# First gating layer in two halves of tokens, statistics and remainder earlier in a step, gating rows normalised on ScalarE

### Which function is being tuned?

```
# x (32, 128, 512), ctx (32, 128, 128), float32; 32 query heads, 8 key/value heads of size 16
x = x + tanh(g_xattn) * attention(layernorm(x), ctx, ctx)      # softmax(q k / 4) v, 4 query heads share a k/v head
z = layernorm(x)                                               # the "gating rows", also the experts' input
logits = tanh(z @ Wg1.T) @ Wg2.T                               # 8 experts, best 2, softmax of the two
out = sum over the two experts of score * (silu(z @ Wup + bup) @ Wdown + bdown)
x = x + tanh(g_ffn) * out
```

### What does the change do?

Six things are changed, all in the first stage:

- the first gating layer is computed for 64 tokens after the first weighted sum and for the other 64 after the second, into the second quarter of bank_c, and its tanh moves to the start of the next step;
- VectorE's statistics of the queries move from the gap before maxima(2) to the gap before maxima(0), with two buffers for their results;
- GpSimd subtracts the weights' remainder (w_lo) first in the next step, and computes the queries' factor ahead of the rows' factor;
- the normalising of the gating rows moves from VectorE to ScalarE, as scale and bias, and GpSimd computes the bias (shift_o);
- the difference of the two best logits is a tensor_scalar in place of a tensor_tensor;
- the semaphores and the hand-over to the second stage follow.

```diff
 # GpSimd, in a step
+                if valid(b1):
+                    pool.wait_ge(w_hi_done, b1 + 1)
+                    g.tensor_tensor(w_lo[:, bass.ds(b1 * WCHUNK, WCHUNK)], wst[:, :],
+                                    w_hi[:, bass.ds(b1 * WCHUNK, WCHUNK)].bitcast(F32),
+                                    ALU.subtract).then_inc(w_lo_done, 1)
                 if valid(b5):
                     ...
                     g.tensor_tensor(x_res[p5_][:, :], x_res[p5_][:, :], z[q5][:, :], ALU.add).then_inc(res_done, 1)
+                if valid(b0):
+                    pool.wait_ge(n_mv, b0 + 1)
+                    wait(pool, n_done, b0 - 1)
+                    wait(pool, n_rs, b0)
+                    g.tensor_tensor(ve_n[:, :], mv_n[p0_][:, 1:2], eps[:, :], ALU.add).then_inc(n_ve, 1)
+                    pool.wait_ge(n_ve, b0 + 1)
+                    g.tensor_tensor(rs_n[p0_][:, :], ve_n[:, :], minus_half[:, :], ALU.pow).then_inc(n_rs, 1)
                     ...
                     g.tensor_tensor(rs_o[:, :], ve_o[:, :], minus_half[:, :], ALU.pow).then_inc(o_rs, 1)
-                if valid(b0):
-                    ...
-                    g.tensor_tensor(rs_n[:, :], ve_n[:, :], minus_half[:, :], ALU.pow).then_inc(n_rs, 1)
-                    pool.wait_ge(w_hi_done, b0 + 1)
-                    g.tensor_tensor(w_lo[:, bass.ds(b0 * WCHUNK, WCHUNK)], wst[:, :],
-                                    ...
+                    pool.wait_ge(o_rs, b5 + 1)
+                    g.tensor_scalar(shift_o[:, :], mv_o[:, 0:1], rs_o[:, 0:1], -1.0, ALU.mult,
+                                    ALU.mult).then_inc(o_shift, 1)
 # ScalarE
-                a.activation(th_sb[:, :], bank_c[0:E, 0:S], ACT.Tanh).then_inc(th_done, 1)
+                a.activation(th_sb[:, :], bank_c[0:E, S:2 * S], ACT.Tanh).then_inc(th_done, 1)
+            def finished_rows(b, q, p):
+                act.wait_ge(o_shift, b + 1)
+                a.activation(z[q][:, :], x_res[p][:, :], ACT.Identity, bias=shift_o[:, 0:1],
+                             scale=rs_o[:, 0:1]).then_inc(z_done, 1)
+                if valid(b7):
+                    gate_tanh(b7)
+                if valid(b6):
+                    finished_rows(b6, q6, p6_)
                 if valid(b4):
                     exps(b4, 1, 0)
                     ...
-                if valid(b6):
-                    gate_tanh(b6)
 # VectorE
-                v.tensor_tensor(gap_all[:, bass.ds(b, 1)], top8[:, 1:2], top8[:, 0:1],
+                v.tensor_scalar(gap_all[:, bass.ds(b, 1)], top8[:, 1:2], top8[:, 0:1], None,
                                 ALU.subtract).then_inc(gap_done, 1)
-                if valid(b6):
-                    finished_rows(b6, q6, p6_)
+                if valid(b0):
+                    ...
+                    v.bn_stats(st_n[:, :], x_in[p0_][:, :]).then_inc(n_stats, 1)
+                    dve.wait_ge(n_stats, b0 + 1)
+                    v.bn_aggr(mv_n[p0_][:, :], st_n[:, :]).then_inc(n_mv, 1)
                 if valid(b2):
                     maxima(0)
                 ...
-                if valid(b0):
-                    ...
-                    v.bn_stats(st_n[:, :], x_in[p0_][:, :]).then_inc(n_stats, 1)
                 if valid(b7):
                     both_masks(b7, p7_)
-                if valid(b0):
-                    dve.wait_ge(n_stats, b0 + 1)
-                    v.bn_aggr(mv_n[:, :], st_n[:, :]).then_inc(n_mv, 1)
                 if valid(b2):
                     maxima(2)
 # TensorE
-            def gate_first(b):
+            def gate_first(b, half):
                 ...
+                tokens = slice(half * S // 2, (half + 1) * S // 2)
                 for c in range(DC):
-                    last = t_.matmul(bank_c[0:E, 0:S], wg1[:, c * E:(c + 1) * E], z_t[:, P * c:P * c + P],
-                                     start=(c == 0), stop=(c == DC - 1))
-                last.then_inc(lg1_done, 1)
+                    last = t_.matmul(bank_c[0:E, S:2 * S][:, tokens], wg1[:, c * E:(c + 1) * E],
+                                     z_t[:, P * c:P * c + P][:, tokens], start=(c == 0), stop=(c == DC - 1))
+                if half == 1:
+                    last.then_inc(lg1_done, 1)
                     ...
                     weighted_sum(b4, r4, 0)
                 if valid(b6):
-                    gate_first(b6)
+                    gate_first(b6, 0)
                 scores(2)
                 ...
                     weighted_sum(b4, r4, 1)
+                if valid(b6):
+                    if valid(b1):
+                        pe.wait_ge(kt_copied, 2 * b1 + 2)
+                    gate_first(b6, 1)
```

More of the change, by code:

```diff
@@ L181, in block_kernel @@
         st_n = sb("st_n", [P, 6], F32, p1)
-        mv_n = sb("mv_n", [P, 2], F32, p1)
+        mv_n = [sb(f"mv_n{i}", [P, 2], F32, p1) for i in range(2)]
         ve_n = sb("ve_n", [P, 1], F32, p1)
-        rs_n = sb("rs_n", [P, 1], F32, p1)
+        rs_n = [sb(f"rs_n{i}", [P, 1], F32, p1) for i in range(2)]
         st_o = sb("st_o", [P, 6], F32, p1)
@@ L188, in block_kernel @@
         rs_o = sb("rs_o", [P, 1], F32, p1)
+        shift_o = sb("shift_o", [P, 1], F32, p1)
         minus_half = sb("minus_half", [P, 1], F32, p1)
@@ L268, in block_kernel @@
         res_stored = [sem(f"res_stored{i}") for i in range(2)]
-        o_stats, o_mv, o_ve, o_rs, z_done = (sem(n) for n in ("o_stats", "o_mv", "o_ve", "o_rs", "z_done"))
+        o_stats, o_mv, o_ve, o_rs, o_shift, z_done = (
+            sem(n) for n in ("o_stats", "o_mv", "o_ve", "o_rs", "o_shift", "z_done"))
         zt_done, zt_copied, lg1_done, th_done, lg2_done, lg_copied = (
@@ L638, in step @@
             def step(s, u):
-                b0 = s - O_LOAD
+                b0, p0_ = s - O_LOAD, (u - O_LOAD) % 2
+                b1 = s - O_NORM
                 b5, p5_, q5 = s - O_GATE, (u - O_GATE) % 2, (u - O_GATE) % RING
                 b7, q7 = s - O_SLOT, (u - O_SLOT) % RING
+                if valid(b1):
[3 more added lines that the diff above has]
+                                    ALU.subtract).then_inc(w_lo_done, 1)
                 if valid(b5):
@@ L645, in step @@
                     g.tensor_tensor(x_res[p5_][:, :], x_res[p5_][:, :], z[q5][:, :], ALU.add).then_inc(res_done, 1)
+                if valid(b0):
[5 more added lines that the diff above has]
+                    g.tensor_tensor(rs_n[p0_][:, :], ve_n[:, :], minus_half[:, :], ALU.pow).then_inc(n_rs, 1)
+                if valid(b5):
                     if TAB0 <= s < TAB0 + 11:
@@ L652, in step @@
                     pool.wait_ge(o_ve, b5 + 1)
+                    wait(pool, z_done, b5)
                     g.tensor_tensor(rs_o[:, :], ve_o[:, :], minus_half[:, :], ALU.pow).then_inc(o_rs, 1)
-                if valid(b0):
[L655 to L658, removed]
-                    g.tensor_tensor(rs_n[:, :], ve_n[:, :], minus_half[:, :], ALU.pow).then_inc(n_rs, 1)
-                    pool.wait_ge(w_hi_done, b0 + 1)
-                    g.tensor_tensor(w_lo[:, bass.ds(b0 * WCHUNK, WCHUNK)], wst[:, :],
-                                    w_hi[:, bass.ds(b0 * WCHUNK, WCHUNK)].bitcast(F32),
-                                    ALU.subtract).then_inc(w_lo_done, 1)
+                    pool.wait_ge(o_rs, b5 + 1)
+                    g.tensor_scalar(shift_o[:, :], mv_o[:, 0:1], rs_o[:, 0:1], -1.0, ALU.mult,
+                                    ALU.mult).then_inc(o_shift, 1)
                 if valid(b7):
@@ L750, in step @@
                 b4 = s - O_OUT
-                b6 = s - O_ROUTE
+                b6, p6_, q6 = s - O_ROUTE, (u - O_ROUTE) % 2, (u - O_ROUTE) % RING
+                b7 = s - O_SLOT
                 def exps(b, half, i):
@@ L854, in tile_step @@
                                  scale=coef[1][:, m:m + 1]).then_inc(scaled, 1)
+            b = B - 1
+            gate_tanh(b - 2)
+            finished_rows(b - 1, (b - 1) % RING, (b - 1) % 2)
             gate_rows(B - 2)
@@ L863, in _ @@
             tile_rows(1)
+            finished_rows(b, b % RING, b % 2)
             gate_rows(B - 1)
@@ L976, in choices_out @@
                 v.tensor_copy(idxf[:, :], idx8[:, 0:2]).then_inc(idxf_done, 1)
[L978 to L982, removed]
             def masks(b, p):
@@ L1018, in step @@
                     v.tensor_tensor(lo, src, hi, ALU.subtract).then_inc(nm_lo, 1)
-                if valid(b6):
-                    finished_rows(b6, q6, p6_)
+                if valid(b0):
+                    dve.wait_ge(x_loaded[p0_], ring2(b0, p0_))
+                    wait(dve, n_mv, b0)
+                    v.bn_stats(st_n[:, :], x_in[p0_][:, :]).then_inc(n_stats, 1)
+                    dve.wait_ge(n_stats, b0 + 1)
+                    v.bn_aggr(mv_n[p0_][:, :], st_n[:, :]).then_inc(n_mv, 1)
                 if valid(b2):
@@ L1035, in step @@
                                     x_in[p1_][:, :].rearrange("s (k g d) -> s k g d", g=G, d=HD),
```

(44 more changed lines are left out.)

### What did one profiled run look like?

The page is one execution under the profiler, slowest core; times in us unless marked ns, Lnnn a source line. Parts: engine busy times, 40 slices in busy tenths (PEclk is TensorE's granted clock), DMA queues, the critical chain, the costliest instruction groups (busy, mean ns, idle before and its releaser), DMA issues.

```text
span 671.6 us, 16703 instructions
## 1 busy us (share of the span) xinstructions
PE 620.8 (92%) x5138; PEld 437.9 (65%) x5138; DVE 539.0 (80%) x1456; ACT 379.9 (57%) x692; POOL 357.5 (53%) x539
## 2 busy tenths in 40 slices
PE   7989999999999999999999988999999999989980
PEld 3445656555555555555555476889998988878860
DVE  3578999999999999999997475667777878867774
ACT  2367777777777777777776523333335454444430
POOL 5214465656565656666665547870044657555553
PEclk9999999999999999999999989999999999999995
DMA  3223445453445353545433677445676999999887
GB/s 106 72 66 104 137 128 175 125 176 127 168 134 172 124 177 120 176 123 175 125 121 111 205 268 268 155 158 171 213 262 203 326 354 351 335 305 344 301 293 264
DMA packets 65044, 129.56 MB, mean 193 GB/s; under 512 B 8641, under 2 KB 12737, under 8 KB 64705
## 3 DMA queue, kind: packets, MB, share of 16 engines
q1 hardware_dynamic: 45072, 78.40, 35.4%
q0 software_dynamic: 10368, 33.56, 15.1%
q10 hardware_dynamic: 9520, 16.54, 7.5%
HBM read 74.20 MB, written 54.26 MB: 191 GB/s over the span
## 4 chain that ended last, share of the span: by engine, by line
PE 56%; DVE 32%; DMA 5%; issue 3%; POOL 1%; SPq 1%; ACT 1%; DVEq 0%; POOLq 0%
DVE nmax L1008 16%; PE s_ps L1299 9%; PE st_ps L1322 5%; PE st_ps L1427 5%; PE st_ps L1429 4%; PE st_ps L1428 4%; DMA expert_out<-y_sb 4%; PE s_ps L1408 4%; DVE junk L943 3%; PE bank_b L1260 3%; DVE st_n L1053 2%; DVE st_o L1043 2%; PE bank_c L1266 2%; PE bank_a L1440 2%; PE bank_a L1439 2%
## 5 line engine op out<-in xcount | busy, mean ns | idle before, releaser
L1008 DVE TENSOR_REDUCE nmax<-s_ps 128x8 f32<-128x1024 f32 x128 | 155.5, 1215 | 33.3 <-PE s_ps L1299 33.2
L759 ACT ACTIVATE probs<-st_ps 128x1024 f32<-128x1024 f32 x128 | 131.2, 1025 | 78.7 <-PE st_ps L1330 78.7
L1299 PE MATMUL s_ps<-k_t,q_t 32*128 32x256 f32 x1024 | 144.9, 399 | 17.3 <-DVE nmax L1008 15.4
L1322 PE MATMUL st_ps<-q_t,k_t 32*128 32x512 f32 x512 | 144.3, 639 | 0.8 <-ACT probs L759 0.5
L1299 PEld LDWEIGHTS s_ps<-k_t,q_t 32*128 32x128 f32 x1024 | 89.7, 184 | 68.5 <-issue 46.1
L701 POOL DMA_INDIRECT y<-expert_out,rows_all x64 | 62.9, 983 | 58.5 <-DMA expert_out<-y_sb 40.6
L1427 PE MATMUL st_ps<-w_hi,zh 128*128 x284 | 86.0, 303 | 1.2 <-DVE zl L1101 1.2
L645 POOL TENSOR_TENSOR x_res<-x_res,z 128x512 f32<-128x512 f32 x32 | 45.3, 1416 | 68.6 <-DVE z L900 68.6
L1428 PE MATMUL st_ps<-w_lo,zh 128*128 x284 | 80.0, 282 | 0.0
L1429 PE MATMUL st_ps<-w_hi,zl 128*128 x284 | 80.0, 282 | 0.0
L838 ACT ACTIVATE t_sb<-u_sb 128x256 f32<-128x256 f32 x71 | 29.7, 418 | 77.2 <-DVE u_sb L1111 77.2
(11 more groups left out here) (193 smaller groups left out, 1425.0 us busy)
## 6 DMA issues: line engine op xcount, KB each, us to landing
expert_out<-y_sb SPq DMA_DIRECT2D x71, 256.0 KB
z_s<-slots ACTq DMA_DIRECT2D x63, 256.0 KB, 4.2
x_in<-in_x SPq DMA_DIRECT2D x32, 256.0 KB, 2.8
wst<-in_w SPq DMA_DIRECT2D x32, 256.0 KB, 4.0
x_res<-in_x SPq DMA_DIRECT2D x32, 256.0 KB, 3.2
x_scratch<-x_res SPq DMA_DIRECT2D x32, 256.0 KB, 2.0
r_in<-x_scratch SPq DMA_DIRECT2D x32, 256.0 KB, 5.5
out<-r_in SPq DMA_DIRECT2D x32, 256.0 KB, 4.9
```

The lines of the kernel that those rows point to most:

```text
L759: a.activation(out, st_ps[:, :].rearrange("t (k n) -> t k n", k=2), ACT.Exp, scale=HD ** -0.5).then_inc(exp_done[half], 1)
L1008: v.tensor_reduce(out, s_ps[:, :].rearrange("s (r g c t) -> s r g c t", r=2, g=2, c=2), X_AXIS, ALU.max, negate=True).then_inc(max_done, 1)
L1299: last = t_.matmul(s_ps[:, HALF * rr + 2 * P * gg:HALF * rr + 2 * P * (gg + 1)], q_t[r2][row:row + ROWS32, P * g_:P * (g_ + 1)], k_t[r2][r ...
L1322: t_.matmul(st_ps[:, HALF * rr:HALF * (rr + 1)], k_t[r][row:row + ROWS32, P * i:P * (i + 1)], q_t[r][row:row + ROWS32, :], start=True, sto ...
```

### How long did it take before?

| | before |
|---|---|
| median time | 672.39 us |
| the profiled execution's own time | 673.55 us |
| its span in the trace | 671.6 us |
| TensorE busy, share of the span | 620.8 us, 92% |
| VectorE busy | 539.0 us, 80% |
| ScalarE busy | 379.9 us, 57% |
| GpSimd busy | 357.5 us, 53% |
| TensorE busy between 100 and 200 us | 95.52 us |
| VectorE busy between 100 and 200 us | 94.90 us |
| ScalarE busy between 100 and 200 us | 75.58 us |
| GpSimd busy between 100 and 200 us | 57.94 us |
| granted clock between 100 and 390 us | 1.00 |
| wst load (256 KB), issue to landing, median | 4.0 us |

### What happened to the run time?

New time over old: 1.0209, so slower.

| | before | after |
|---|---|---|
| median time | 672.75 us (4 runs) | 687.42 us (4 runs) |
| the profiled execution's own time | 673.55 us | 686.27 us |
| its span | 671.6 us | 684.5 us |
| start of the last maximum of the first stage | 364.35 us | 378.35 us |

The changed kernel is slower: the ratio after to before is 1.0209, with a 95% interval of 1.0168 to 1.0249. The last maximum comes 14.0 us later, out of a span 12.9 us longer, so the whole loss lies in the first stage.

What follows compares the result with a forecast made beforehand. The attention stage's 26 steps of 11.09 us were taken as bound by TensorE and VectorE handing over one score buffer; 0.5 to 0.6 us less each gave 13 to 16, taken as 14 us: 658.5 us, range 653 to 667.

Steps and rivals of the forecast that it cites:

- The step that failed: Before the last maximum: the slot sum's 0.83 us beside GpSimd's remainder need not delay that maximum once the remainder moves.
- The way to slower that was named: Attention steps: late staging buffer delays weights, ScalarE stalls, 0.7 us added in each of 26 steps; 676 us, slower 0.06.
- The chance of 0.06 for slower: Whole kernel: chance given to a slower result, against 0.87 for faster by over 0.3% and 0.07 for within 0.3%.
- The milder rival: Gating layer in the attention stage: halves cost 0.7 us each, leaving about 6 us of gain; no chance of its own.
- the 14 us: Attention stage: total gain taken from 13 to 16 us over 26 steps, as first and last steps gain less.
- The gain of a step, 0.5 to 0.6 us: Attention stage: each step of 11.09 us should lose this much, in about 26 steps.
- the halves of the gating layer: Before the third scores: half the tokens take about 0.5 us, so those scores start 0.5 us earlier.
- The idle time of 0.44 us before the first scores: TensorE's wait for a maximum, 0.44 us a step, should hold nearly all of the second gating half.
- VectorE's was not counted by itself: VectorE loses query statistics in the third-scores gap and the gating rows' normalising; the statistics fit there; no separate size.
- ScalarE's load: ScalarE in each step: about 0.6 us more work, covered by its 2.2 us wait for scores.

### Why was the prediction wrong?

The forecast was 658.5 us against 672.75 before; the kernel took 687.42 us.

**The main cause.** Putting the weights' remainder (w_lo) first in a step places this GpSimd subtraction (1.28 us) directly behind the two scatters of finished rows, at the moment when VectorE computes the low part of the row maxima into nm_parts by a small subtraction. That instruction then took about 2.13 us in place of 0.30 us, ending within 0.2 us of the remainder, in 18 steps (in one of them 1.94 us). It stands ahead of the first of the four score maxima of a step and of TensorE's transposes of its result, so such a step takes about 12.15 us in place of 10.60 us. Seventeen such steps, and the last full one at 11.37 us, add up to 27 us. With the remainder made to wait for the subtraction, and nothing else altered, the last maximum of the first stage came at 352.05 us in place of 378.35 us, and the kernel took 661.15 us. With the remainder put back it took 663.91 us. With that one move made in the kernel before, it took 703.06 us.

**The step that failed** is the term that the sum doesn't have: a cost of the remainder at its new place. The prediction said "with the remainder moved, the last maximum need not come later", and left it there. For the slot sum, a small VectorE instruction ahead of the last maximum, it had read that it was stretched to 0.83 us beside the remainder, and that was right: it took about 0.10 us once the remainder was gone and about 1.0 us with it put back. But an instruction that holds another holds whatever stands beside it at its new place too. The neighbours there could be read in the trace of the kernel before: the nm_parts subtraction ran from 255.63 to 255.93 and the second scatter started at 255.87. A slot sum shorter by about 0.7 us brings the scatters forward past the start of the subtraction (from 0.24 us behind it to 0.30 us ahead of it), and the moved remainder follows them. The runs showed up to 1.83 us more on the subtraction and 1.55 us more a step, where the prediction had put nothing.

**The way to slower that was named** was another one: a late staging buffer and ScalarE waiting for weights. It isn't what happened: in the changed kernel ScalarE waited 0.2 us for them between 100 and 330 us. Such waits do appear in the kernels with shorter steps: 2.5 us in three waits with the remainder held back by the added wait, where one of them made a step of 11.33 us, and 5.7 us in eight with the remainder where it was, so they aren't owed to its new place alone. The chance of 0.06 for slower was too low, as only this way to it had been priced. The milder rival, halves of the gating layer that cost 0.7 us each, was also mis-summed by its own figures: 0.2 us more at each half in 26 steps is about 10 us, which leaves about 4 us of the 14 us and not 6 us.

**The gain of a step, 0.5 to 0.6 us, was about right** where nothing is held: 11.09 us became 10.60 to 10.62 us between two steps of the changed kernel without a hold, and 10.60 us with the remainder waiting. That kernel was 12.1 us faster than before (4 to 14 us by its interval), against 14 us forecast for the change.

**Its parts were mis-sized.** The prediction let the halves of the gating layer bring 0.5 us a step, with nearly all of the second half in idle time. With the collision out of the way, the whole layer in one piece gave 10.77 us a step and the halves 10.60 us: 0.42 us came at the third scores, 0.26 us went back in the rest of the step. The idle time of 0.44 us before the first scores, in which the second half was to be hidden, was only 0.24 us once VectorE had less to do: the two gains drew on the same idle time. That the total came out near the forecast is in part luck, since this part was too large and VectorE's was not counted by itself. The larger part, 0.32 us (11.09 to 10.77), came with the layer still whole: VectorE is rid of normalising the gating rows, its query statistics lie where that stood, and the slot sum isn't held. With the slot sum held again, and the halves in place, the step was 0.17 us longer (10.77 us). How these three share the 0.32 us wasn't tried further.

**ScalarE's load** was no hindrance. It takes 0.80 us for the gating rows and not the estimated 0.6 us, and the kernel at 661.15 us carries that too.

A rule bears on this. The Trainium skill, page "SBUF — State Buffer", section "Who interferes with whom", says that a VectorE instruction with two SBUF inputs contends with a GpSimd instruction that reads SBUF, since its second input comes through a shared read interface, and that issue order decides who blocks. On what contends the traces agree: the nm_parts subtraction (2.13 us) and the slot sum (0.83 and 0.99 us) read two SBUF tensors and end within 0.2 us of the remainder, while the maxima, which read PSUM, keep their 1.2 us. On the order they agree for the slot sum, which starts 0.46 us behind the remainder (252.75 against 252.29). The nm_parts subtraction is the one held though its record starts 0.69 us ahead of the remainder's (253.29 against 253.98). The section also infers that descriptor generation doesn't contend with such a VectorE instruction; the subtraction that took 0.30 us inside a scatter agrees.

### What carries over to other kernels?

When a move frees one instruction from a collision, look up what lies beside the moved one at its new place, after all the other shifts that it causes, and price a full hold of it. A large GpSimd operation on SBUF should be tied by a wait to a stretch in which VectorE has neither an operation with two SBUF inputs nor a large tensor_scalar from SBUF to SBUF: in these runs both kinds were held. A kernel whose steps have two lengths in the same schedule can point to such a race. Split work off a critical gap only after counting what idle time is really left where the other half goes.

### What did the runs show of the hardware?

- The hold began ahead of the recorded start of the GpSimd instruction. The subtraction started at 253.29, inside the scatter, and the remainder's record starts only at 253.98, yet the subtraction lasted until the remainder's end. With the remainder not yet released, the subtraction at the same place took 0.30 us. So a GpSimd instruction that is ready behind a scatter seems to hold VectorE already; that it takes hold in advance is inferred, not measured.
- The hold can fall on the instruction behind. With the remainder alone moved in the kernel before, four steps had the subtraction at 0.30 us, and the tensor_scalar behind it (128x512, one SBUF tensor and two per-partition factors) took 2.13 to 2.25 us in place of 0.56 us. It too started ahead of the remainder's record (118.81 against 119.36) and ended 0.3 us behind its end. The statistics that stand there in the changed kernel took their usual 0.69 us beside the remainder (277.74).
- In the changed kernel the subtraction began 0.30 us (to 0.01 us) behind the second scatter in most steps, held and unheld alike: the same schedule gave 2.13 us or 0.30 us. What decides between them stays open.
- A first gating half of 64 tokens took 0.54 us of TensorE's time between the start of its matmuls and the next scores (252.70 to 253.24), about half of the 0.97 us of 128 tokens.
